# The last five key rounds of an attention and FFN kernel run four lanes at once, in three rotating pairs of PSUM banks

**Profile.** The page is one execution under the profiler, slowest core; times in us unless marked ns, Lnnn a source line. Parts: engine busy times, 40 slices in busy tenths (PEclk is TensorE's granted clock), DMA queues, the critical chain, the costliest instruction groups (busy, mean ns, idle before and its releaser), DMA issues.

```text
span 179.6 us, 2077 instructions; the slowest of 8 cores (151.5 to 179.6 us)
## 1 busy us (share of the span) xinstructions
PE 160.2 (89%) x755; PEld 57.2 (32%) x759; DVE 93.9 (52%) x147; ACT 92.4 (51%) x160; POOL 39.9 (22%) x63
## 2 busy tenths in 40 slices
PE   7999997999999999799999999999998496378792
PEld 2334533323333233232223233233223131125350
DVE  3216777505377357896564216150601697966951
ACT  0215790533387594595652732524335939984430
POOL 6000000004990005008970000010000104059400
PEclk9999998555799999995555555555579979569999
DMA  3899999977000000000000000000000000000011
GB/s 116 275 294 314 297 363 268 285 262 334 2 2 4 0 0 0 5 0 0 0 4 0 2 4 0 0 0 4 0 0 0 0 0 0 2 2 0 4 58 58
DMA packets 4796, 13.28 MB, mean 74 GB/s; under 512 B 673, under 2 KB 689, under 8 KB 4018
## 3 DMA queue, kind: packets, MB, share of 16 engines
q1 hardware_dynamic: 4640, 13.14, 22.3%
q10 hardware_dynamic: 146, 0.00, 0.0%
HBM read 12.59 MB, written 0.52 MB: 73 GB/s over the span
## 4 chain that ended last, share of the span: by engine, by line
PE 74%; DVE 13%; ACT 5%; issue 4%; POOL 2%; DVEq 0%; ACTq 0%; POOLq 0%
PE mx L309 17%; PE ks L321 14%; PE pv L354 12%; PE ks L271 5%; PE mx L283 5%; DVE max_cols L570 5%; PE ks L439 3%; PE mx L408 3%; PE mx L366 2%; PE ks L432 2%; DVE k_rows L730 2%; PE ks L295 2%; DVE hstat L736 1%; ACT k_rows L895 1%; ACT probs L906 1%
## 5 line engine op out<-in xcount | busy, mean ns | idle before, releaser
L833 ACT ACTIVATE probs<-ks 128x512 f32<-128x512 f32 x64 | 34.8, 596 | 47.1 <-PE ks L321 47.1
L321 PE MATMUL ks<-q_rows,k_rows 19*128 19x512 f32 x128 | 56.0, 912 | 0.0
L570 DVE TENSOR_REDUCE max_cols<-mx 128x2 f32<-128x1024 f32 x32 | 38.6, 1223 | 24.0 <-PE mx L309 23.9
L309 PE MATMUL mx<-k_rows,q_rows 19*128 19x512 f32 x128 | 39.6, 754 | 2.7 <-DVE max_cols L570 2.0
L968 POOL TENSOR_SCALAR raw<-raw,wstat 128x512 f32<-128x512 f32 x32 | 22.6, 733 | 49.4 <-DVE wstat L588 49.4
L354 PE MATMUL pv<-probs,vone 128*32 128x256 f32 x256 | 27.3, 513 | 0.2 <-ACT o_sums L838 0.2
L439 PE MATMUL ks<-zeros 128*128 128x512 bf16 x38 | 14.6, 533 | 6.0 <-ACT k_rows L895 4.4
L321 PEld LDWEIGHTS ks<-q_rows,k_rows 19*128 19x128 f32 x128 | 15.4, 249 | 6.6 <-ACT probs L833 3.6
L354 PEld LDWEIGHTS pv<-probs,vone 128*32 128x32 f32 x256 | 5.9, 124 | 35.2 <-issue 31.0
L813 ACT ACTIVATE spare<-raw 128x1024 bf16<-128x1024 f32 x16 | 16.8, 1049 | 0.0
L309 PEld LDWEIGHTS mx<-k_rows,q_rows 19*128 19x128 f32 x128 | 10.6, 208 | 17.9 <-issue 11.1
(11 more groups left out here) (137 smaller groups left out, 173.0 us busy)
## 6 DMA issues: line engine op xcount, KB each, us to landing
raw<-w SPq DMA_DIRECT2D x8, 1024.0 KB, 18.0
wqk_in<-wqk SPq DMA_DIRECT2D x4, 256.0 KB, 9.6
g_all<-ln_g SPq DMA_DIRECT2D x1, 1024.0 KB, 16.1
b_all<-ln_b SPq DMA_DIRECT2D x1, 1024.0 KB, 17.8
xs<-x SPq DMA_DIRECT2D x2, 256.0 KB, 5.2
out<-raw SPq DMA_DIRECT2D x2, 256.0 KB, 2.0
wv_in<-wv SPq DMA_DIRECT2D x1, 256.0 KB, 6.4
b_all<-b SPq DMA_DIRECT2D x1, 256.0 KB, 14.2
```

The lines of the kernel that those rows point to most:

```text
L309: mm = pe.matmul(mx[:, bank + b], q_rows[lane(j), g, P * i:P * (i + 1)], k_rows[lane(j), g], start=True, stop=True)
L321: pe.matmul(ks[:, bank], k_rows[lane(j), g, P * i:P * (i + 1)], q_rows[lane(j), g], start=True, stop=True).then_inc(ks_ready, 1)
L570: dve.tensor_reduce(cols, mx[:, bank:bank + 2], AX, ALU.max, negate=True).then_inc(mx_read, 1)
L833: act.activation(probs[:, r % ROUNDS, j], ks[:, bank], ACT.Exp).then_inc(ks_read, 1)
```

**Timings so far.**

| what | before |
|---|---|
| time, median of 3 runs | 181.49 us (181.47 to 181.57) |
| the profiled execution: its own time, its span | 181.46 us, 179.6 us on core 4 |
| the other seven cores' spans | 151.5 to 155.1 us |
| busy on core 4: TensorE, VectorE, ScalarE, GpSimd | 89%, 52%, 51%, 22% |
| core 4, 85 to 130 us: granted clock | 0.50 |
| key tiles' matmuls (L321) | x128, 56.0 us busy |
| exponentials (L833), 128 x 512 each | x64, 34.8 us busy, 596 ns each |
| row maxima (L570), 128 x 1024 each | x32, 38.6 us busy, 1223 ns each |

**Task.**

```python
# per core: x is 256 x 512 (channels x time), 16 heads of 16 channels; att is 512 x 512 for each head
Q, K, V = proj(Wq), proj(Wk), proj(Wv)                    # einsum('oc,bct->bto')
att = einsum('bhqd,bhkd->bhqk', Q, K) / sqrt(Dh) + b[0]
att = softmax(att * m + (1.0 - m) * NEG_INF)              # m: mask of the keys
y = einsum('bhqk,bhkd->bhqd', att, V)                     # back to 256 x 512
# FFN on the 256 rows of y, 512 -> 2048 -> 512
h = silu(bitlinear158(y, w1, b1))                         # rms norm, 8-bit rows, weights cut to -1, 0, 1
h = layer_norm(gelu(h), ln_g, ln_b)
out = x + bitlinear158(h, w2, b2)
# weight_quant needs mean(abs(w)) of the whole of w1 and of w2
```

**Patch.** Slots end at 22 (`SLOTS = BURSTS - LEAD`); the rounds 11 to 15 (`LATE`) run as key rounds: four lanes one after the other into two pairs of banks, of three pairs in turn (two of `mx`, one of `ks`), and one exponential for each pair, 128 x 1024. The last group's row of maxima, the turns of the attention's sums and of y go through `ks`'s third bank. The projection of q's third group stands ahead of the slots instead of in slot 1, two zero matmuls stand ahead of max burst 8, two of w2's eight sums are VectorE's (slots 8 and 12), and ScalarE's other six, the split of b1 and some clips of w1 change slots.

```diff
-Q_SLOT = {1: 2, 9: 3}
+SLOTS = BURSTS - LEAD
+LATE = range(SLOTS // 2, GROUPS * TT)
+Q_SLOT = {9: 3}
-W1_DVE_SLOT = {16: 1, 18: 3, 20: 5, 22: 7}
-W1_ACT_SLOT = {17: 0, 19: 2, 21: 4, 23: 6}
-SUMS_SLOT = (9, 17, 25)
+W1_DVE_SLOT = {16: 1, 18: 3, 20: 5, 21: 7}
+W1_ACT_SLOT = {15: 0, 17: 2, 19: 4, 21: 6}
+W2_ACT_SLOT = {1: 0, 3: 1, 5: 2, 9: 3, 11: 4, 13: 5}
+W2_DVE_SLOT = {8: 6, 12: 7}
+SUMS_SLOT = (9, 17)
...
+        first_free = 2 * (MAX_USES.index(("max", BURSTS - 2)) % 2)
+        last_free = 2 - first_free
+        pairs = [mx[:, first_free:first_free + 2], ks[:, 0:2], mx[:, last_free:last_free + 2]]
+        single = ks[:, 2]
...
+                def key_round(r):
+                    g, i = r // TT, r % TT
+                    if i == 0:
+                        pe.wait_ge(row_added, 1)
+                    for half in range(2):
+                        n = 2 * (r - LATE[0]) + half
+                        if n == 0:
+                            pe.wait_ge(mx_read, MAX_USES.index(("max", BURSTS - 2)) + 1)
+                        elif n == 1:
+                            pe.wait_ge(ks_read, len(KEY_USES))
+                        elif n == 2:
+                            pe.wait_ge(mx_read, len(MAX_USES))
+                        else:
+                            pe.wait_ge(pair_read, n - 2)
+                        for b in range(2):
+                            j = 2 * half + b
+                            mm = pe.matmul(pairs[n % 3][:, b], k_rows[lane(j), g, P * i:P * (i + 1)], q_rows[lane(j), g],
+                                           start=True, stop=True)
+                        mm.then_inc(pair_ready, 1)
...
                 project_k(1, 0, 1)
                 row_out(0)
+                pe.wait_ge(mask_used, 1)
+                idle(pv[:], 2)
                 for m in range(TILES, LEAD):
                     max_burst(m)
-                for b in range(BURSTS):
-                    if b + LEAD < BURSTS:
-                        max_burst(b + LEAD)
+                project_q(2, 0, 1)
+                for b in range(SLOTS):
+                    max_burst(b + LEAD)
                     key_burst(b)
                     if b >= 2:
                         values(b // 2 - 1, b % 2)
...
-                    if b == 24:
+                for r in LATE:
+                    key_round(r)
+                    if r == GROUPS * TT - TT - 1:
+                        last_row_out()
+                    if r == GROUPS * TT - TT:
                         turn_sums(0)
-                    if b == 25:
+                    if r == GROUPS * TT - TT + 1:
+                        make_y(0)
+                    if r == GROUPS * TT - 1:
+                        turn_inv(0)
+                    values(r - 1, 0)
+                    values(r - 1, 1)
+                    if r == GROUPS * TT - TT:
                         turn_sums(1)
-                    if b == 26:
-                        make_y(0)
-                    if b == 28:
-                        turn_sums(2)
-                    if b == 30:
+                    if r == GROUPS * TT - TT + 2:
                         turn_y(0)
-                        turn_inv(0)
+                turn_sums(2)
                 first_product(0, 0)
...
+                def abs_sum(n):                       # VectorE
+                    dve.wait_ge(w_loaded[1][n // 2], 16)
+                    dve.tensor_reduce(wsum[:, 1, n:n + 1], raw[:, 1, n // 2, halves_of_chunk(n)], AX, ALU.add,
+                                      apply_absolute_value=True).then_inc(abs_summed_dve, 1)
...
-                    if b == 12:
+                    if b in W2_DVE_SLOT:
+                        abs_sum(W2_DVE_SLOT[b])
+                    if b == 14:
                         split_b1()
...
+                def exps_of_round(r):                 # ScalarE
+                    for half in range(2):
+                        n = 2 * (r - LATE[0]) + half
+                        act.wait_ge(pair_ready, n + 1)
+                        if half == 0:
+                            ge(act, pv_done, r - ROUNDS + 1)
+                        act.activation(probs[:, r % ROUNDS, 2 * half:2 * half + 2], pairs[n % 3], ACT.Exp).then_inc(pair_read, 1)
```

More of the change, by code:

```diff
@@ L55 @@
 ROUNDS = 4
-Q_SLOT = {1: 2, 9: 3}
+SLOTS = BURSTS - LEAD
+LATE = range(SLOTS // 2, GROUPS * TT)
+Q_SLOT = {9: 3}
 K_SLOT = {3: 2, 11: 3}
-ROW_SLOT = {TILES * g - 2: g for g in range(1, GROUPS)}
+ROW_SLOT = {TILES * g - 2: g for g in range(1, GROUPS - 1)}
 MEAN_SLOT = {2: 0, 17: 1}
-W1_DVE_SLOT = {16: 1, 18: 3, 20: 5, 22: 7}
-W1_ACT_SLOT = {17: 0, 19: 2, 21: 4, 23: 6}
-SUMS_SLOT = (9, 17, 25)
+W1_DVE_SLOT = {16: 1, 18: 3, 20: 5, 21: 7}
[3 more added lines that the diff above has]
+SUMS_SLOT = (9, 17)
 def max_uses():
@@ L69, in max_uses @@
     uses += [("max", m) for m in range(TILES, LEAD)]
-    for b in range(BURSTS):
-        if b + LEAD < BURSTS:
-            uses.append(("max", b + LEAD))
+    for b in range(SLOTS):
+        uses.append(("max", b + LEAD))
         for slots, name in ((K_SLOT, "k"), (ROW_SLOT, "row"), (MEAN_SLOT, "mean")):
@@ L79, in key_uses @@
 def key_uses():
-    uses = [("q", 0), ("q", 1), ("v", 0), ("v", 1)]
-    for b in range(BURSTS):
+    uses = [("q", 0), ("q", 1), ("v", 0), ("v", 1), ("q", 2)]
+    for b in range(SLOTS):
         uses += [("key", b, j) for j in KEY_LANES[b % 2]]
@@ L162, in build @@
         pv = ctx.enter_context(nc.psum_tensor("pv", [P, 512], F32))
[L163 to L168, removed]
+        first_free = 2 * (MAX_USES.index(("max", BURSTS - 2)) % 2)
+        last_free = 2 - first_free
+        pairs = [mx[:, first_free:first_free + 2], ks[:, 0:2], mx[:, last_free:last_free + 2]]
+        f1_bank = [[pairs[1][:, 0], pairs[1][:, 1], pairs[2][:, 0], pairs[2][:, 1]],
+                   [pairs[0][:, 0], pairs[0][:, 1], pairs[1][:, 0], pairs[1][:, 1]]]
+        single = ks[:, 2]
+        o_turn = single.rearrange("p (k i d e) -> p k i d e", k=TT, i=GH, d=DH)
+        y_rows = y_quant_turn = single
+        inv_turn = [bank[0:NPROD, 0:P // 2].bitcast(BF16) for bank in (ks[:, 1], mx[:, first_free + 1])]
+        prod = [pv[:], single]
         x_loaded, wqk_loaded = [sem(f"x_loaded{k}") for k in range(CT)], [sem(f"wqk_loaded{g}") for g in range(GROUPS)]
@@ L176, in build @@
         cols_cleared, vone_ready, consts_ready = sem("cols_cleared"), sem("vone_ready"), sem("consts_ready")
-        mask_spread, dve_step = sem("mask_spread"), sem("dve_step")
+        mask_spread, mask_used, dve_step = sem("mask_spread"), sem("mask_used"), sem("dve_step")
         mx_ready, mx_read, ks_ready, ks_read = sem("mx_ready"), sem("mx_read"), sem("ks_ready"), sem("ks_read")
+        pair_ready, pair_read, row_turned, row_added = sem("pair_ready"), sem("pair_read"), sem("row_turned"), sem("row_added")
         pv_done, o_evac = sem("pv_done"), sem("o_evac")
@@ L183, in build @@
         w1_ready_act, w1_ready_dve, w2_ready = sem("w1_ready_act"), sem("w1_ready_dve"), sem("w2_ready")
+        abs_summed_dve = sem("abs_summed_dve")
         y_made, y_ready, y_sq, y_max, y_var, y_rms = (sem(n) for n in ("y_made", "y_ready", "y_sq", "y_max", "y_var", "y_rms"))
@@ L215, in key_use, with wait_exps @@
             return n, n % KEY_BANKS
-        def exps_of(r):
-            return KEY_USES.index(("key", 2 * r + 1, KEY_LANES[1][1])) + 1
+        def wait_exps(eng, r):
+            if r in LATE:
+                eng.wait_ge(pair_read, 2 * (r - LATE[0] + 1))
+            else:
+                eng.wait_ge(ks_read, KEY_USES.index(("key", 2 * r + 1, KEY_LANES[1][1])) + 1)
         with nc.Block() as block:
@@ L322, in key_burst, with last_row_out @@
                                   start=True, stop=True).then_inc(ks_ready, 1)
+                def key_round(r):
[10 more added lines that the diff above has]
+                            pe.wait_ge(mx_read, len(MAX_USES))
+                        else:
+                            pe.wait_ge(pair_read, n - 2)
[4 more added lines that the diff above has]
+                        mm.then_inc(pair_ready, 1)
+                def last_row_out():
+                    g = GROUPS - 1
+                    pe.wait_ge(mx_read, MAX_USES.index(("max", BURSTS - 1)) + 1)
+                    for i in range(TT):
+                        mm = pe.transpose(single[:, P * i:P * (i + 1)], max_cols[:, g % 2, i], ident[:])
+                    mm.then_inc(row_turned, 1)
                 def row_out(g):
@@ L338, in mean_weight @@
                     n, bank = max_use("mean", i)
-                    pe.wait_ge(abs_summed[i], 2 * WCH)
+                    pe.wait_ge(abs_summed[i], 2 * WCH - (0, len(W2_DVE_SLOT))[i])
+                    if i:
+                        pe.wait_ge(abs_summed_dve, len(W2_DVE_SLOT))
                     pe.wait_ge(mx_read, n - 1)
@@ L351, in values @@
                     if part == 0:
-                        pe.wait_ge(ks_read, exps_of(r))
+                        wait_exps(pe, r)
```

(70 more changed lines are left out.)

**After the run.** Faster: a run takes 14.8% less time than it did.

The kernel after takes 154.56 us (154.54 to 154.6, 4 runs), the kernel before 181.51 us (181.47 to 181.57, 4 runs): a ratio of 0.8515, 95% interval 0.849 to 0.8539. The change makes the kernel 27.0 us faster; 9.5 us were forecast.

A forecast was written before the change was run, and what follows sets the result against it. TensorE on core 4, at half clock from about 82 to 130 us, was taken to bound the kernel. 181.5 - 10.1 for five saved spells + 0.5 for VectorE's sums gave 172.0 us, between 150 and 178.

The forecast's parts named there:

- That TensorE on the slowest core bounds the time, at half clock: Core 4, half speed from about 82 to 130 us: the chain of waits there runs through nothing but matmuls.
- Four lanes take what two lanes take, 2.01 us a round saved: Last ten slots, now five rounds: all four lanes in one go, each round losing one of two 2.01 us spells.
- Five such savings at the low clock, 10.1 us, are the sum: Late rounds: 5 x 2.01 = 10.1 us saved at the low clock, at most 5.3 us at the full clock.
- Everything else moves little: Q's third projection and w2's sums are the same work elsewhere; two sums on VectorE cost perhaps 0.5 us.
- The two risks: The clock, both ways: no drop gives about 150 us, a drop some 20 us earlier about 185 us.
- a kernel without any drop: Moved work closes the gaps ahead of the drop; the slowest core ends like core 5, less 4 to 5 us: about 150 us.
- The slower side, an earlier drop: New gaps in slots 8 to 14 drop one core's clock some 20 us earlier: about 185 us; chance of slower 0.18.

**Why the prediction missed the size.**

The main cause: before, the slowest core lost TensorE's full clock at 81.5 us and ran the whole rest of the attention and the first FFN products, 51 us, at half of it, though TensorE was busy without a gap (48.0 of 48.0 us up to 129.5 us). After, the slowest core loses it at 72.5 us and has it back at 90 us, because the late rounds run four lanes of key tiles at once. With nothing but this order undone (two lanes, half of the value products, two lanes, the other half) the kernel took 171.0 us instead of 154.6 us, and the low clock lasted to the FFN again. The second cause is the early part (q's third projection and two matmuls of zeros ahead of the slots, two of w2's sums on VectorE), without which the kernel took 165.5 us. The late rounds alone bring 16.0 us, the early part alone 8.7 us (172.8 us in three of four executions), both 27.0 us.

**That TensorE on the slowest core bounds the time, at half clock.** Right. With the early part alone, three executions took 172.8 us, the slowest core at a mean clock of 0.820; one took 152.9 us, with the long stretch on no core. The kernel before took 157.0 us in two of 18 executions, when none of its cores was below a mean clock of 0.934.

**Four lanes take what two lanes take, 2.01 us a round saved.** Right as a mechanism, a little too high in size. The first late round took 2.27 us for four lanes at the low clock, against two spells of 2.01 us, which saves 1.75 us. The Trainium skill (TensorE: Matmul & The Clock Gate, "Part 3: Packing small matmuls") has matmuls in separate row groups run side by side, with 3.07 times the rate for four of them; the trace agrees that they overlap, four lanes taking 2.27 us where two take 2.01 us.

**Five such savings at the low clock, 10.1 us, are the sum.** This is the step that failed. It took the clock as given: low from the drop to the FFN, or never low. There was a third course, in which the drop comes and the new rounds end it. On the slowest core the stretch from the first late tile to the first FFN product went from 37.0 to 20.2 us, which saves 16.8 us instead of 10.1. At full clock four lanes at once save 4.4 us (148.3 us for the quickest core with the lanes two by two, 143.9 us for the quickest after); by that estimate the other 12.0 of the 16.4 us that the order is worth are the clock.

**What ended it.** In the slots ahead of the late rounds four lanes run together as well, 2.0 us of them to each 1.0 us of value products, and the clock stayed low there. In the late rounds it is about 2 us of keys to 2 us of value products, which use all 128 rows, and some transposes on 128 rows. Twelve cores, in the traces of four kernels with these rounds, entered them at the half clock; all twelve had the full one back 4.5 to 10.6 us after their first late tile. With the lanes two by two, 4.0 us of keys to 2.0 us of values, it did not come back before the FFN on the one core that was traced at the half clock; with seven zero matmuls on all 128 rows added to that order, it did after 9.0 us. In these runs a busy TensorE was not enough: in the traces read here the clock rose out of the second low stretch after value products for about as long as keys, after the zero matmuls, or at the FFN, whose products use 128 rows. Whether it is the rows or something that goes with them was not told apart.

The Trainium skill (TensorE: Matmul & The Clock Gate, "Part 1: The HAM clock gate") says that sustained matmul activity releases the throttle. The trace does not agree for the mix of key tiles and value products before: from 92.8 to 129.5 us core 4 was busy for 36.70 us of 36.70 at a clock of 0.50. Here the measurement decides.

Work on 128 rows did not end every low stretch at once. Before, on core 4, the projection of q left the half clock as it was, and the clock rose at 47.3 us, during the projection of k:

```profile
34.90 3.78 PE L271 MATMUL ks<-xs,wqk_in 128*128 128x512 f32 x4
...
45.21 2.99 PE L283 MATMUL mx<-xs,wqk_in 128*128 128x512 f32 x4
```

On two other cores of that execution the same projection of q, from 34.65 to 38.4 us, was followed by the rise at 39.8 us.

**Everything else moves little.** Wrong: sized at a loss of 0.5 us, the early part gains 11.0 us beside the late rounds (165.5 to 154.6). The early projection and the two zero matmuls are worth 4.0 us of it: with them out, the 17.5 us stretch at 30 us was back on three cores, and the slowest had 10.2 us at the half clock there and a second stretch of 17 us. The moved sums of w2 are worth at least 3.7 us, and 9.8 us by the median. Work "the same elsewhere" is not the same when where it stands decides on the clock. How the moved sums do it stays open.

**The two risks.** For a kernel without any drop about 150 us were forecast. That did not happen, and the four cores with no drop ahead of the FFN spanned 143.9 to 144.5 us. So it is luck that 154.6 us lies in the range of 150 to 178 us: its low end was meant for a kernel without a drop, and the slowest core has one of 17 us. The slower side, an earlier drop, did happen: 72.5 us instead of 81.5. But it is earlier only as the slots themselves are, and it follows the same stretch with VectorE on the chain, from 77.5 to 80.9 us before and from 68.7 to 72.2 us after. The first and the last item of it, on the chain of core 4 before, and what the engines did meanwhile (the stretch, its length, then busy us of TensorE, its weight loads, VectorE, ScalarE and GpSimd, the clock, the DMA share and GB/s: TensorE was busy for 3.10 of 3.50 us):

```profile
77.51 1.23 DVE max_cols L570
...
79.79 1.14 DVE max_cols L570
```

```profile
77.50:81.00 3.50, 3.10 (x30) 1.23 (x30) 3.46 (x5) 3.11 (x8) 0.00 (x0) 1.00 0.00 0
```

and after:

```profile
68.73 1.23 DVE max_cols L627
...
71.01 1.15 DVE max_cols L627
```

That this stretch causes the drop is not shown: nothing here was run without it.

**What took some back.** At the full clock the late rounds meet a new wait. Between the key tiles of round 14 and the turn of y that TensorE waits for lies the chain of y, after on core 4:

```profile
93.82 1.94 ACT probs L914 x2
95.76 0.50 ACT y L925
...
97.28 0.57 POOL ystat L1087
...
98.64 0.50 DVE raw L724
99.18 0.66 PE ks L428 x4
```

From 93.8 to 99.2 us nothing of TensorE is on the chain. TensorE itself had key tiles and values for most of it and stood idle for the last 1.7 us. Before, this work was hidden behind slots: on core 5, from 86.3 us to the end of the attention's slots and into the FFN at 112.0 us, the chain ran through TensorE alone (key tiles, values, turns).

**What to carry to other kernels.**

Where a program shares its time with the clock that TensorE is granted, read the clock by stretches on all cores before summing durations: a change of order that saves little by itself (4.4 us here) can be worth three times that (16.4 us) by ending a low stretch early. Ask of each low stretch what ended it, and whether the changed order brings such work sooner; and treat zero or moved full-height work near a drop as a change of the clock, not as filler. Take more than one execution: the slowest core is the one with the worst stretches, and which core it is changes from run to run.

**What the runs showed of the hardware.**

- TensorE stayed at 1.2 GHz for 51 us and was busy without a gap for the first 48 of them (36.70 of 36.70 us in the last part, 20.7 of them key tiles of 19 rows in two lanes and 10.9 value products). It was not idleness that kept it there.
- Nor did the clock fall after a long gap: in the 34.0 us ahead of the drop at 81.5 us TensorE was busy for 32.25 us, and its longest gap in the last 7 us was 0.4 us.
- The same kernel falls into a few distinct courses of the clock. Before, spans of 151.4, 154, 155, 157 and 179.6 us stood side by side on the eight cores, and the place of the 179.6 us core changed between executions. With the early part alone three executions took 172.8 us and one 152.9 us; the kernel before took 157.0 us in 2 of 18 executions, in which no core had the long stretch. The Trainium skill (TensorE: Matmul & The Clock Gate, "Part 1: The HAM clock gate") says that the gate's window is free-running and is not reset when a kernel starts. The different courses of one kernel fit with that; no run here shows the window itself.
- After, the worst course is 152.5 us. Core 4 had it in the first execution, core 0 and core 6 in the second, which is why four times agree within 0.06 us although the cores change places.
